# A new first stage for an eight-core attention and feed-forward block: norms for the f16 scales, K first, two load queues, four stack banks

**Profiler page.** One profiled execution on the slowest core, in us unless ns is written; L12 is line 12 of the kernel. 1 busy time (PEld: TensorE's weight loads), 2 busy tenths in 40 slices (PEclk: granted clock), 3 DMA queues, 4 the chain that ended last, 5 costly groups with the idle time before them and its releaser, 6 DMA issues.

```text
span 197.5 us, 3562 instructions; the slowest of 8 cores (194.0 to 197.5 us)
## 1 busy us (share of the span) xinstructions
PE 163.2 (83%) x1373; PEld 93.6 (47%) x1373; DVE 130.6 (66%) x244; ACT 122.4 (62%) x143; POOL 91.8 (46%) x120
## 2 busy tenths in 40 slices
PE   0189899897989999796997699999949984958993
PEld 0133357755445554354574344455612544545771
DVE  4893936792569976893598426479894048989521
ACT  2070459289765864867895756999993299806020
POOL 3500870069805857968439706313876033171220
PEclk9999999999999999999999999999975799997999
DMA  6997997999100000000006150000000001010101
GB/s 125 267 311 258 355 295 94 280 337 382 76 0 0 5 0 3 0 0 3 0 3 206 28 196 0 0 0 3 0 2 0 0 0 56 0 53 0 41 15 53
DMA packets 4328, 17.03 MB, mean 86 GB/s; under 512 B 844, under 2 KB 844, under 8 KB 2776
## 3 DMA queue, kind: packets, MB, share of 16 engines
q1 hardware_dynamic: 4168, 16.80, 27.5%
q10 hardware_dynamic: 144, 0.00, 0.0%
HBM read 15.76 MB, written 1.05 MB: 85 GB/s over the span
## 4 chain that ended last, share of the span: by engine, by line
PE 43%; DVE 18%; ACT 13%; POOL 13%; issue 9%; DMA 2%; POOLq 0%; ACTq 0%; DVEq 0%
PE bank L280 14%; DVE neg_max L1068 6%; PE bank L474 5%; PE bank L506 5%; PE bank L498 4%; ACT stage L727 3%; PE bank L345 3%; POOL rope_mem L899 3%; PE bank L358 2%; ACT xn_mem L744 2%; PE bank L471 2%; PE bank L406 2%; DMA posT<-in_pos 2%; POOL f_rms L873 1%; ACT L727 1%
## 5 line engine op out<-in xcount | busy, mean ns | idle before, releaser
L506 PE MATMUL bank<-identf 128*128 128x128 f32 x206 | 26.5, 280 | 0.0
L704 ACT ACTIVATE pv_mem<-bank,e_scale 128x1024 f32<-128x1024 f32 x16 | 17.8, 1115 | 13.2 <-PE bank L386 13.0
L506 PEld LDWEIGHTS bank<-identf 128*128 128x128 f32 x206 | 24.9, 193 | 1.7 <-issue 0.7
L1068 DVE TENSOR_REDUCE neg_max<-bank 128x8 f32<-128x1024 f32 x16 | 19.6, 1222 | 9.3 <-PE bank L358 9.3
L899 POOL TENSOR_TENSOR rope_mem<-rope_mem 128x512 f32<-128x512 f32 x8 | 10.0, 1274 | 21.9 <-DVE rope_mem L1056 21.9
L280 PE MATMUL bank<-Wq_sb,xT 128*128 128x512 f32 x32 | 18.4, 695 | 1.6 <-ACT xT L677 1.6
L474 PE MATMUL bank<-w1T,xqT 128*128 128x512 bf16 x64 | 19.6, 437 | 0.0
L498 PE MATMUL bank<-w2T,zqT_mem 128*128 128x512 bf16 x64 | 16.1, 406 | 3.5 <-ACT zqT_mem L760 3.5
L280 PE MATMUL bank<-Wkv_sb,cT 128*128 128x512 f32 x32 | 16.8, 620 | 0.8 <-DVE neg_max L1068 0.8
L280 PE MATMUL bank<-Wo_sb,aT 128*128 128x512 f32 x32 | 16.8, 620 | 0.0
L722 ACT ACTIVATE stage<-bank,f_dq 128x512 f32<-128x512 f32 x16 | 10.3, 687 | 8.6 <-PE bank L474 8.6
(11 more groups left out here) (198 smaller groups left out, 363.3 us busy)
## 6 DMA issues: line engine op xcount, KB each, us to landing
stage<-in_w1T SPq DMA_DIRECT2D x4, 1024.0 KB, 16.3
stage<-in_w2T SPq DMA_DIRECT2D x3, 1024.0 KB, 28.8
rows<-in_x SPq DMA_DIRECT2D x4, 256.0 KB, 11.5
Wq_sb<-in_Wq SPq DMA_DIRECT2D x1, 1024.0 KB, 9.0
Wkv_sb<-in_Wkv SPq DMA_DIRECT2D x2, 512.0 KB, 11.6
Wo_sb<-in_Wout SPq DMA_DIRECT2D x1, 1024.0 KB, 25.1
w2T<-in_w2T SPq DMA_DIRECT2D x1, 1024.0 KB, 31.7
stage<-in_ln_g SPq DMA_DIRECT2D x1, 1024.0 KB, 5.6
```

The source lines that it names most:

```text
L506: pe.matmul(where[:, 0:P], identf[:, :], identf[:, :], start=True, stop=True)
L704: act.activation(probs[j % 2], shifted_octet, ACT.Exp, scale=e_scale[:, t:t + 1]).then_inc(s_exp, 1)
L1068: dve.tensor_reduce(neg_max[:, 8 * j:8 * j + 8], score_octet.rearrange("p i (a n) -> p (i a) n", n=P), AX_X, ALU.max, negate=True).then_in ...
```

**Old kernel.**

| what | us |
|---|---|
| time, median of 3 runs (199.07 to 199.41) | 199.23 |
| time of the profiled execution | 199.3 |
| its span on the slowest core (the cores span 194.0 to 197.5) | 197.5 |
| issue to landing: Wq (issued at 1.18) | 9.0 |
| issue to landing: context (issued at 1.66) | 9.8 |
| issue to landing: the two halves of Wkv (K's half issued at 2.12) | 10.6 and 12.6 |

**Reference program.**

```python
x = x + tanh(g_xattn[0]) * xattn(layernorm(x), ctx, pos, pos, Wq, Wkv, Wout, bout)
x = x + tanh(g_ffn[0]) * ffn(layernorm(x), ...)       # bitlinear, silu, gelu, layer norm, bitlinear
# xattn, 32 heads of 16, 128 tokens, context of 256 features:
q = rope((x @ Wq).reshape(b, n, 32, 16), pos)
k, v = split(ctx @ Wkv)                               # k through rope too
w = softmax(einsum('bqhd,bkhd->bhqk', q, k) * scale)
out = einsum('bhqk,bkhd->bqhd', w, v).reshape(b, n, 512) @ Wout + bout
```

**Change tried.** The four scales come from sums of squares instead of maxima: ScalarE squares and sums K's weights and half of Wq, VectorE takes bounds from maxima of the context and of the other half of Wq, one product with ones spreads all of them over the partitions, and GpSimd takes the inverse root. Wq is loaded in two halves on SyncE's queue, K's weights and the context on ScalarE's. TensorE computes K of tile 0 before Q. VectorE's statistics of tile 0 come first and the selector steps (`pick`) later; VectorE makes K's rope sum and low half of tile 0, which GpSimd made before. The four stacks of tile 0 go to four PSUM banks, and its score octets alternate between two pairs of banks; Q and K of tile 1 move among them, and most of the products that only kept TensorE busy (`awake`) go. The constants of the scales change with them.

```diff
-        NB = 2 + NT
-        big_rows, big_all = bS[0], bS[1]
+        stk_bank = [[bS[0], bS[1], bR[1], bR[2]]] + [[bR[1], bR[2], bR[1], bR[2]]] * (NT - 1)
+        first_octets = [score_octet, shifted_octet, score_octet, shifted_octet]
+        NN = 2 + NT
+        norm_all = bS[1]
+        square_junk = [pv_mem[:, n, :].bitcast(BF16) for n in range(2)]
...
-                sp.dma_start(Wq_sb[:, :, :], Wq).then_inc(s_mat[0], 16)
-                sp.dma_start(cT[:, :, :, :], ctxT).then_inc(s_ctx, 16)
-                sp.dma_start(Wkv_sb[:, :, 0:D], Wkv[:, :, 0:D]).then_inc(s_mat[1], 16)
+                sp.dma_start(Wq_sb[:, 0:2, :], Wq[:, 0:2, :]).then_inc(s_mat[0], 16)
+                sp.dma_start(Wq_sb[:, 2:4, :], Wq[:, 2:4, :]).then_inc(s_wq2, 16)
                 sp.dma_start(rows[:, 1, :], x[1, :, :]).then_inc(s_x[1], 16)
                 sp.dma_start(Wkv_sb[:, :, D:2 * D], Wkv[:, :, D:2 * D]).then_inc(s_mat[3], 16)
...
-                def maxima_of_weights_transposed():
-
-                    pe.wait_ge(s_big, 3)
-                    pe.transpose(big_rows[0:NB, 0:P], big[:, :], identf[:, :]).then_inc(s_bigT, 1)
-
-                def maxima_of_weights_everywhere():
-
-                    pe.wait_ge(s_bigtop, 1)
-                    pe.matmul(big_all[:, 0:NB], big_top[0:NB, 0:1].broadcast_to([NB, P]), identf[0:NB, 0:NB],
-                              start=True, stop=True).then_inc(s_bigall, 1)
+                def norms_everywhere():
+
+                    pe.wait_ge(s_ssq_act, 2)
+                    pe.wait_ge(s_ssq_dve, 1)
+                    pe.wait_ge(s_consts, 5)
+                    pe.matmul(norm_all[:, 0:NN], ones[:, :], ssq[:, 0:NN], start=True, stop=False)
+                    pe.matmul(norm_all[:, 0:1], ones[:, :], ssq[:, NN:NN + 1], start=False,
+                              stop=True).then_inc(s_norms, 1)
 
...
                     pe.wait_ge(s_qhi, 2 * t + n // 2 + 1)
-                    pe.wait_ge(s_qlo, 2 * t + n // 2 + 1)
-                    if n == 0:
+                    wait_low(pe, t, n // 2)
+                    if t == 0:
+                        pe.wait_ge(s_rope, 2)
+                        if n == 1:
+                            pe.wait_ge(s_tab, 1)
+                    elif n == 0:
...
+                    elif t == 0:
+                        at_least(pe, s_max, j - 1)
                     else:
                         pe.wait_ge(s_max, t * NOC + j)
+                    octet = first_octets[j] if t == 0 else score_octet
...
-                        pe.wait_ge(s_tab, 4)
+                        pe.wait_ge(s_sel, 3)
+                        pe.wait_ge(s_max, NOC)
...
                 rows_transposed(0)
-                some(queries(0), KD)
-                keys_next = keys(0)
+                some(keys(0), 99)
+                queries_next = queries(0)
+                some(queries_next, 2)
+                pe.wait_ge(s_wq2, 16)
+                some(queries_next, 1)
+                norms_everywhere()
+                some(queries_next, 99)
+                rows_transposed(1)
+                some(values(0), 99)
+                queries_next = queries(1)
+                some(queries_next, 3)
+                for n in range(4):
+                    stack_chunk(0, n)
+                score(0, 0)
+                score(0, 1)
+                some(queries_next, 99)
+                keys_next = keys(1)
+                score(0, 2)
                 some(keys_next, 1)
-                maxima_of_weights_transposed()
-                maxima_of_weights_everywhere()
+                score(0, 3)
                 some(keys_next, 99)
-                some(values(0), 99)
-                rows_transposed(1)
-                some(queries(1), 99)
-                stack_chunk(0, 0)
-                stack_chunk(0, 1)
-                keys_next = keys(1)
-                some(keys_next, 1)
-                stack_chunk(0, 2)
-                some(keys_next, 99)
-                stack_chunk(0, 3)
-                awake(4, bS[0])
-                for j in range(NOC):
-                    score(0, j)
-                    awake(4 if j < 3 else 8, bS[0])
+                awake(6, bR[0])
                 maxima_transposed(0)
...
 
                 with nc.allow_non_contiguous_dma("two positions a token"):
                     act.dma_start(posT[:, :, :], pos).then_inc(s_pos, 16)
+                act.dma_start(Wkv_sb[:, :, 0:D], Wkv[:, :, 0:D]).then_inc(s_mat[1], 16)
+                act.dma_start(cT[:, :, :, :], ctxT).then_inc(s_ctx, 16)
+                act.wait_ge(s_consts, 5)
+                fetch_table(ACT.Sin, 0)
                 rows_out(0)
+                act.wait_ge(s_mat[1], 16)
+                act.activation(square_junk[0].rearrange("p (c n) -> p c n", c=KC), Wkv_sb[:, :, 0:D], ACT.Square,
+                               accum_out=ssq[:, 1:2]).then_inc(s_ssq_act, 1)
                 act.wait_ge(s_red, 1)
                 act.activation(sinT[:, :, :, 1], red[:, :, :], ACT.Sin).then_inc(s_trig, 1)
                 act.activation(sinT[:, :, :, 0], red[:, :, :], ACT.Sin, scale=-1.0).then_inc(s_trig, 1)
                 act.activation(cosT[:, :, :], redc[:, :, :], ACT.Sin).then_inc(s_trig, 1)
-                fetch_table(ACT.Exp)
-                values(0)
+                act.wait_ge(s_mat[0], 16)
+                act.activation(square_junk[1].rearrange("p (c n) -> p c n", c=2), Wq_sb[:, 0:2, :], ACT.Square,
+                               accum_out=ssq[:, 0:1]).then_inc(s_ssq_act, 1)
+                fetch_table(ACT.Exp, 1)
                 rows_out(1)
                 high_half(0, 0)
                 high_half(0, 1)
                 stack_out(0, 0)
                 stack_out(0, 2)
+                values(0)
...
                 deviations(1, 2)
                 normalised(1)
+                pool.wait_ge(s_tab, 1)
+                pool.tensor_tensor(norm_rec[:, :], norm_pow[:, :], neg_half[:, :].broadcast_to([P, NN]),
+                                   ALU.pow).then_inc(s_root, 1)
                 rotated(0, 0)
-                rotated(0, 1)
                 low_half(0, 0)
-                low_half(0, 1)
...
+                statistics(0)
                 dve.wait_ge(s_pos, 16)
...
-                pick = Steps(dve, s_sel, 0)
-                pick.then(dve.tensor_tensor(sel[:, :], identb[:, 0:32], identb[:, 32:64], ALU.add))
-                pick.then(dve.tensor_tensor(sel[:, :], sel[:, :], identb[:, 64:96], ALU.add))
-                pick.then(dve.tensor_tensor(sel[:, :], sel[:, :], identb[:, 96:128], ALU.add))
-                pick.then(dve.tensor_copy(is_lo[:, :], sel[:, 2:3]))
-                pick.then(dve.tensor_scalar(not_lo[:, :], sel[:, 2:3], -1.0, 1.0, ALU.mult, ALU.add))
-                statistics(0)
...
-                dve.wait_ge(s_mat[0], 16)
-                dve.tensor_reduce(big[:, 0:1], Wq_sb[:, :, :], AX_XY, ALU.max,
-                                  apply_absolute_value=True).then_inc(s_big, 1)
                 dve.wait_ge(s_ctx, 16)
-                dve.tensor_reduce(big[:, 2:2 + NT], cT[:, :, :, :].rearrange("p t c n -> p t (c n)"), AX_X, ALU.max,
-                                  apply_absolute_value=True).then_inc(s_big, 1)
-                dve.wait_ge(s_mat[1], 16)
-                dve.tensor_reduce(big[:, 1:2], Wkv_sb[:, :, 0:D], AX_XY, ALU.max,
-                                  apply_absolute_value=True).then_inc(s_big, 1)
-                dve.wait_ge(s_bigT, 1)
-                dve.tensor_reduce(big_top[0:NB, :], big_rows[0:NB, 0:P], AX_X, ALU.max).then_inc(s_bigtop, 1)
+                dve.tensor_reduce(top[:, 0:NT], cT[:, :, :, :].rearrange("p t c n -> p t (c n)"), AX_X, ALU.max,
+                                  apply_absolute_value=True).then_inc(s_top, 1)
+                dve.wait_ge(s_wq2, 16)
+                dve.tensor_reduce(top[:, NT:NT + 1], Wq_sb[:, 2:4, :], AX_XY, ALU.max,
+                                  apply_absolute_value=True).then_inc(s_top, 1)
+                dve.wait_ge(s_top, 2)
+                dve.scalar_tensor_tensor(ssq[:, 2:NT + 3], top[:, :], 2.0 * D, top[:, :], ALU.mult,
+                                         ALU.mult).then_inc(s_ssq_dve, 1)
                 statistics(1)
...
                 tab = Steps(dve, s_tab, 0)
-                dve.wait_ge(s_bigall, 1)
-                tab.then(dve.tensor_scalar(big_pow[:, :], big_all[:, 0:NB], TINY, None, ALU.max))
-                tab.then(dve.tensor_single_scalar(big_pow[:, :].bitcast(U32), big_pow[:, :].bitcast(U32), EXPONENT,
+                dve.wait_ge(s_norms, 1)
+                tab.then(dve.tensor_scalar(norm_pow[:, :], norm_all[:, 0:NN], TINY * TINY, None, ALU.max))
+                dve.wait_ge(s_root, 1)
+                tab.then(dve.tensor_single_scalar(norm_rec[:, :].bitcast(U32), norm_rec[:, :].bitcast(U32), EXPONENT,
                                                   ALU.bitwise_and))
-                tab.then(dve.reciprocal(big_rec[:, :], big_pow[:, :]))
```

(79 more changed lines are left out.)

**Forecast.** One serial chain over the first 39 us, from loads to row maxima, was taken to bound the kernel. Gains 0.2 + 1.2 + 1.5 = 2.9 us, less 0.2 us for a lower clock, gave 196.5 us, range 194.8 to 198.4.

**Outcome.** The kernel now needs 0.64% more time.

| what | before | after |
|---|---|---|
| time, median of 7 runs each (us) | 199.41 | 200.57 |
| ratio after / before, with 95% interval | | 1.0064 (1.0044 to 1.0084) |
| span of the slowest core in the profiled execution | 197.5 | 198.9 |

The changed kernel is 0.64% slower, about 1.2 us.

What follows compares the result with a forecast made beforehand.

Steps and rivals of the forecast that it cites:

- less 0.2: After the sum of gains: 0.2 us given back for a lower TensorE clock later.
- near 11 us, so no gain there: Projections of tile 0: K, now first, waits for the context and starts near 11 us, where Q began at 11.12.
- its way to the other side: First loads: context lands after 13.5 us, queues sharing engines; K, scales, rope move about 3 us: 199.9 us; slower 0.10.
- rope starts about where it did, 0 to 0.5 us earlier: Scales before the rope: two round trips fall away, a GpSimd power step (about 0.8 us with hops) comes in.
- The two round trips between TensorE and VectorE: Scale chain before the rope: they fall away while a GpSimd power step comes in; rope 0 to 0.5 us earlier.
- Halves and stacks: Rope to scores: sharing with VectorE saves about 1.2 us; four banks' gain eaten by selector steps and tile 2 statistics.
- Scores: First three maxima of tile 0: alternating banks remove three waits of 0.50 us, 1.5 us.
- The carry to the end: From the first shifted product at 39.08 us nothing is edited, so a gain there moves the end by nearly as much.

**Why the prediction was wrong.**

The forecast was 196.5 us, 2.9 us faster less 0.2; the kernel became 1.2 us slower (200.57 against 199.41 us, ratio 1.0064, 1.0044 to 1.0084).

**Main cause, which the prediction priced at nothing.** It put the start of K at "near 11 us, so no gain there", which also meant no loss. Measured over the eight cores, the first projection of tile 0 began at 13.67 us instead of 11.17, +2.50 us. With only the five first loads put back on one queue, in the order x, K's weights, context, Wq, it began at 9.73 us and the kernel took 197.21 us, 3.4 us less than the changed one and 2.2 us less than before.

The step that failed was to count on the second queue to bring K's operands in beside Wq without delay; the prediction gave no number for that. In the kernel before, Q needed x and Wq, 1.25 MB, which on the slowest core had landed at 10.2 us (issue 1.18 plus 9.0), and on all eight cores the last thing that Q waited for was no load but the normalised and transposed x, with 0.78 us of idle TensorE. K needs the context and its weights, and on the slowest core those two had landed at 11.5 and 12.7 us, after 2.25 MB. Moving them to a second queue moved no bytes out of their way: in the changed kernel the last of Wq landed at about 10.7 to 13.2 us on the eight cores, where all of it had been in at 7.9 to 10.2 us, so the two queues' loads came in interleaved; the context landed at 12.4 to 14.7 us, and K began right behind it. With all loads on one queue in the old order, K still began at 13.73 us and the time was 200.51 us. The change swapped Q for K without letting K's bytes go first. The Trainium skill, "DMA: Bandwidth & Descriptors", section "Issuing engines are not separate DMA queues", says that transfers started by several engines run on the same 16 DMA engines, interleave with each other, and save only the time to issue them; these runs agree that the second queue bought nothing, and with the order of use on two queues the kernel took 198.80 us against 197.21 on one.

**The same mechanism stood in the prediction as its way to the other side,** at 199.9 us with a chance of 0.10: the context landing after 13.5 us because both queues share the engines. On the slowest core K began at 14.39 us, and the kernel took 200.57 us. The mechanism was named and given the wrong weight, although the landing times before already showed 12.7 us for the pair.

**Second cause: the step "rope starts about where it did, 0 to 0.5 us earlier".** From the first product to the rope it took 10.29 us in the mean instead of 9.48, +0.81 us. The two round trips between TensorE and VectorE that fell away saved 0.4 us in the mean (7.26 us from the first product to the last pass that spreads the scales, then 6.83). From the end of that pass to the rope it was 1.84 us on the slowest core before and 3.11 after, 1.27 us more where about 0.8 was forecast, because a root on GpSimd now stands in between. GpSimd took 1.33 us for it, on six columns, where the prediction had carried over 0.56 us from one column, and VectorE waited 1.53 us for it. With the loads in order and the scales from maxima again the kernel took 195.45 us, against 197.21 us with norms; in that gap is also the time that the root then waits on GpSimd behind the layer norm of tile 1, 0.9 us in the mean.

**Halves and stacks: the direction right, the size in part by luck.** The sum's term was 1.2 us; measured 10.38 us from rope to scores before and 9.13 after, -1.25 us. Not foreseen was that TensorE now stands idle for 2.52 us ahead of the stacks, and that on five of eight cores the granted clock then fell to 0.50 and the 32 transposes took 3.3 to 3.5 us instead of 1.95. On the three cores that kept the clock the stage took 8.71 us, a gain of 1.67 us, on the other five 9.31 to 9.47. So the edits themselves gave more than forecast, and a cost that the prediction had at nothing in this stage took part of it back.

**Scores: right.** Forecast 1.5 us, three waits of 0.50 us; measured 7.92 us from the first score to the first shifted product before, 6.27 after, -1.65 us.

**The carry to the end: about right, if the latest core is taken.** The first shifted product moved by +0.41 us in the mean and by +1.2 us on the latest core, and the time by +1.2 us. With the loads in order it moved by -2.85 us in the mean (36.10 - 38.95), by -2.1 us on the latest core, and the time by -2.2 us; with the scales from maxima as well by -4.3 us on the latest core, and the time by -4.0 us. The core that is latest there need not be the one that ends last: before, core 1 was latest and core 7 ended last.

So the sum was 0.2 + 1.2 + 1.5 = 2.9 us of gain; the measured terms are -2.50 and -0.81 us of loss and 1.25 and 1.65 us of gain, in the mean over cores. Both gains were there, and the loads and the scale chain took more than all of them. The late loads are the main cause: putting them in order, and nothing else, took 3.4 us off the changed kernel.

**What to carry to other kernels.**

Before swapping which product comes first, add up the bytes that must have landed for it in the issue order, over all queues together, and compare that with the bytes of the product it replaces; then let the loads follow the new order. A chain with fewer steps is not a shorter chain in time when a new step takes longer than those it replaces: price each step by a row with the same shape, and see what stands ahead of it in its engine's program. On eight cores read the stage from every core, since the metric takes the latest one, and a mean of +0.4 us can be +1.2 us there.

**What the runs showed of the hardware that was not expected.**

With two load queues at the start some cores were slow: 138 to 185 GB/s between 4 and 10 us on four cores of the changed kernel and 151 to 161 on three with two queues in order of use, against 194 to 311 on every core of the profiled kernels whose first weights came by one queue with the same first stage or with that of before. The slow cores were not the same ones in both, and in a third profile with the changed kernel's loads only one core was under 190 GB/s, so this is a risk, not a rule. What makes a core slow stays open.

The granted clock fell to 0.50 after an idle of TensorE of about 2.5 us in the middle of a busy stage, on five of eight cores of the changed kernel, while others with the same idle kept 1.00. Over the four profiled kernels with an idle of 2.5 to 2.9 us there, the changed one and those with only the loads moved, 12 of 32 cores fell; in the three without it (the kernel before, the one with scales from maxima, the one with products in that idle) none of 24 did from 24 to 36 us. The Trainium skill, "TensorE: Matmul & The Clock Gate", section "Part 1: The HAM clock gate", says that "the default state is throttled, and activity releases the throttle"; the rows agree in so far as in this stage the lower level came only behind that idle, though on 12 of 32 cores and not on all, and with products in the idle the clock stayed at 1.00 on all eight.

GpSimd's power step took 0.56 us for one column and 1.33 us for six.
